# First attention: the mask added by VectorE's fused add-and-minimum, and a new order of work within a unit

**Profile.** One profiled execution on the slowest core, in us unless ns is written; L12 is line 12 of the kernel. 1 busy time (PEld: TensorE's weight loads), 2 busy tenths in 40 slices (PEclk: granted clock), 3 DMA queues, 4 the chain that ended last, 5 costly groups with the idle time before them and its releaser, 6 DMA issues. The chain is left out here.

```text
span 1771.7 us, 37876 instructions
## 1 busy us (share of the span) xinstructions
PE 1548.9 (87%) x13283; PEld 1234.1 (70%) x13374; DVE 1227.7 (69%) x2335; ACT 887.0 (50%) x1879; POOL 1001.4 (57%) x738
## 2 busy tenths in 40 slices
PE   3799999999968866899999999874699999999996
PEld 2577677777646654565656665464599999999996
DVE  3478877777767862888888888848755565655653
ACT  1566666666643324555555554320156555565553
POOL 3776766767404531555555555600277777777774
PEclk8899999999989987999999999955799999999998
DMA  6546555564410014343443434076177777777774
GB/s 210 165 132 192 166 162 183 140 194 136 140 53 2 0 41 107 87 108 95 102 103 93 112 92 107 23 277 233 66 202 220 208 212 219 208 221 219 203 224 111
DMA packets 113211, 255.59 MB, mean 144 GB/s; under 512 B 12480, under 2 KB 72128, under 8 KB 106880
## 3 DMA queue, kind: packets, MB, share of 16 engines
q1 hardware_dynamic: 72432, 151.31, 29.2%
q0 software_dynamic: 37440, 102.26, 21.1%
q10 hardware_dynamic: 3280, 1.25, 0.3%
HBM read 193.70 MB, written 61.08 MB: 144 GB/s over the span
## 5 line engine op out<-in xcount | busy, mean ns | idle before, releaser
L1102 POOL TENSOR_TENSOR c_pr<-c_pr,c_rden 128x1024 f32<-128x1024 f32 x128 | 247.5, 1934 | 246.4 <-DVE c_rden L1152 246.4
L1927 PE MATMUL e_ps_y<-e_w_high,e_hT 128*128 128x256 f32 x1248 | 231.6, 285 | 10.8 <-DMA e_w_low<-weights_low,low_at 10.7
L1911 PE MATMUL e_ps_h<-e_rowsT,e_w_high 128*128 128x256 f32 x1248 | 238.3, 284 | 1.6 <-DMA e_w_low<-weights_low,low_at 1.6
L336 ACT ACTIVATE a_pr<-a_ps_s,a_nmx 128x256 f32<-128x256 f32 x512 | 202.3, 492 | 56.2 <-DVE a_nmx L475 56.2
L1744 ACT ACTIVATE e_h<-e_ps_h,e_b_now 128x256 f32<-128x256 f32 x312 | 129.4, 465 | 167.8 <-PE e_ps_h L1911 151.5
L1133 DVE TENSOR_REDUCE c_mxb<-c_ps_s 128x64 bf16<-128x1024 f32 x128 | 152.8, 1194 | 85.8 <-PE c_ps_s L1254 82.6
L1911 PEld LDWEIGHTS e_ps_h<-e_rowsT,e_w_high 128*128 128x128 f32 x1248 | 200.9, 192 | 2.0 <-issue 2.0
L1927 PEld LDWEIGHTS e_ps_y<-e_w_high,e_hT 128*128 128x128 f32 x1248 | 191.3, 189 | 14.5 <-issue 14.1
L1802 POOL DMA_INDIRECT e_w_low<-weights_low,low_at x156 | 163.3, 1047 | 61.3 <-issue 35.4
L1848 DVE TENSOR_TENSOR e_hT<-e_h,e_hT 128x512 fp32r<-128x512 f32 x156 | 108.5, 696 | 111.4 <-ACT e_hT L1752 110.7
L1027 ACT ACTIVATE c_pr<-c_ps_s 128x1024 f32<-128x1024 f32 x128 | 131.3, 1026 | 99.8 <-PE c_ps_s L1263 98.3
(11 more groups left out here) (225 smaller groups left out, 3367.3 us busy)
## 6 DMA issues: line engine op xcount, KB each, us to landing
a_w_whole<-in_w SPq DMA_DIRECT2D x16, 1024.0 KB, 7.4
weights_low<-a_w_low SPq DMA_DIRECT2D x16, 1024.0 KB, 5.5
w<-in_w SPq DMA_DIRECT2D x8, 2048.0 KB, 22.5
k_parts<-a_k_parts SPq DMA_DIRECT2D x16, 384.0 KB, 2.6
q_parts<-a_q_parts SPq DMA_DIRECT2D x16, 384.0 KB, 3.7
a_k_stacked<-k_parts SPq DMA_DIRECT2D x16, 384.0 KB
a_q_stacked<-q_parts SPq DMA_DIRECT2D x16, 384.0 KB, 4.7
k_parts<-c_k_parts SPq DMA_DIRECT2D x16, 384.0 KB, 2.6
```

Of the source, the lines that this page charges most:

```text
L336: last = act.activation(pr[:, par, QT * i + t, :], ps_s[:, par, i, t, :], ACT.Exp, bias=nmx[:, par, QT * i + t:QT * i + t + 1], scale=-1.0)
L1102: pool.tensor_tensor(pr[:, i, qs, :], pr[:, i, qs, :], rden[:, (2 * i + u) % DENS, :].unsqueeze(2).to_broadcast([P, HQ, H]), ALU.mult)\
L1911: last = pe.matmul(ps_h[:, f, :], w1_pair((w_high, w_low)[a], p)[:, c, P * (f % 2):P * (f % 2 + 1)], rowsT[b][:, c, :], start=c == 0 and ( ...
L1927: last = pe.matmul(ps_y[:, t, :], hT[a][:, p % 2, i, P * t:P * (t + 1)], w2_pair((w_high, w_low)[b], p)[:, i, :], start=p == 0 and t == 0 ...
```

**Timings so far.**

| | us |
|---|---|
| median of 3 runs | 1777.46 |
| lowest to highest | 1774.29 to 1777.77 |
| the profiled execution's own time | 1773.61 |
| its span in the profile | 1771.7 |
| TensorE busy (matmuls) | 1548.9 (87%) |
| VectorE busy | 1227.7 (69%) |
| GpSimd busy | 1001.4 (57%) |
| ScalarE busy | 887.0 (50%) |

**Computes.**

```python
Q = (query @ Wq.T + bq).reshape(b, s, 16, 16).transpose(0, 2, 1, 3)
K = (key @ Wk.T + bk).reshape(b, s, 16, 16).transpose(0, 2, 1, 3)
V = (value @ Wv.T + bv).reshape(b, s, 16, 16).transpose(0, 2, 1, 3)
scores = jnp.einsum('bhqd,bhkd->bhqk', Q, K) / jnp.sqrt(jnp.float32(D_K))
scores = jnp.where(mask == 0, -jnp.inf, scores)
attn = jax.nn.softmax(scores, axis=-1)
x = jnp.einsum('bhqk,bhkd->bhqd', attn, V)
x = x.transpose(0, 2, 1, 3).reshape(b, s, D_MODEL)
return x @ Wo.T + bo
...
x = x + _L0_xattn_ref(_layernorm(x, axis=-1), ctx_1024, ctx_1024, mask, ...)
```

**Patch.**

- The mask matmul is gone, and with it the identity and the mask in bfloat16. The mask is kept in float32.
- VectorE's minimum over a head (one instruction of 128x512) becomes two fused instructions of 128x256. Each adds the mask to the scores from PSUM, writes the sum to SBUF (`masked`, two units deep), and gives the minimum of the row. ScalarE's exponential reads that sum instead of PSUM.
- The scores have one PSUM bank for each of the two heads instead of two, so the scores of a head wait for the minimum of the same head of the unit before. The bank that is won becomes a second step bank: steps xnT, k, the first half of the turned results and onT use the first, q, v, the second half and y use the second.
- TensorE makes the scores of unit u + 2 first, then the step, then turns both heads; before, scores and turning alternated, head by head, after the step. VectorE takes the minima of unit u + 2 first and copies the turned numerators last; before, the other way round. ScalarE does the numerators ahead of xnT.
- Steps q and k move from units 0 and 1 to units 1 and 2, so that units 0 to 7 hold one step each. The steps ahead of the first batch are ordered to match.

```diff
-        mask_b = sb("mask_b", [P, QT, S], BF16)
-        ident_b = sb("ident_b", [P, P], BF16)
+        mask_f = sb("mask_f", [P, QT, S])
+        masked = sb("masked", [P, 2, 2, QT, S])
...
-        ps_step = ctx.enter_context(nc.psum_tensor("a_ps_step", [P, 512], F32))
+        ps_step = [ctx.enter_context(nc.psum_tensor(f"a_ps_step{i}", [P, 512], F32)) for i in range(2)]
         ps_o = ctx.enter_context(nc.psum_tensor("a_ps_o", [P, 512], F32))
-        ps_s = ctx.enter_context(nc.psum_tensor("a_ps_s", [P, 2, 2, QT, S], F32))
+        ps_s = ctx.enter_context(nc.psum_tensor("a_ps_s", [P, 2, QT, S], F32))
         ps_t = ctx.enter_context(nc.psum_tensor("a_ps_t", [P, 2, QT, S], F32))
...
             def step_xnT(b):
                 act.wait_ge(xnT_ps, b + 1)
-                act.activation(xnT[:, :, :], step4, ACT.Copy).then_inc(xnT_ready, 1)
+                act.activation(xnT[:, :, :], step4[0], ACT.Copy).then_inc(xnT_ready, 1)
 
             def step_k(b):
                 act.wait_ge(k_ps, b + 1)
-                k.take(act, b, step4, bk)
+                k.take(act, b, step4[0], bk)
 
             def step_q(b):
                 act.wait_ge(q_ps, b + 1)
-                q.take(act, b, step4, minus_bq, -SCALE)
+                q.take(act, b, step4[1], minus_bq, -SCALE)
 
             def numerators(b, u, par):
                 n = b * U + u
                 for i in range(2):
                     act.wait_ge(nmx_ready, 2 * n + i + 1)
                     for t in range(QT):
-                        last = act.activation(pr[:, par, QT * i + t, :], ps_s[:, par, i, t, :], ACT.Exp,
+                        last = act.activation(pr[:, par, QT * i + t, :], masked[:, par, i, t, :], ACT.Exp,
                                               bias=nmx[:, par, QT * i + t:QT * i + t + 1], scale=-1.0)
...
                     if not (last and u == U - 1):
                         numerators(b, u + 1, (u + 1) % 2)
                     if u == 0 and ahead:
+                        step_xnT(b + 2)
+                    if u == 1 and ahead:
                         step_q(b + 2)
-                    if u == 1 and ahead:
+                    if u == 2 and ahead:
                         step_k(b + 2)
                     if u == 6 and not first:
                         act.wait_ge(onT_ps, b)
-                        act.activation(onT[:, :, :], step4, ACT.Copy).then_inc(onT_ready, 1)
+                        act.activation(onT[:, :, :], step4[0], ACT.Copy).then_inc(onT_ready, 1)
                     act.wait_ge(t_ps, 2 * (b * U + u) + 2)
                     act.activation(prT[:, u % 4, 1, :, :], ps_t[:, 1, :, :], ACT.Copy).then_inc(prT_act, 1)
...
                 if not isinstance(b, int) or n >= 2:
                     dve.wait_ge(pr_ready, 2 * (n - 1))
                 for i in range(2):
-                    rows = slice(QT * i, QT * (i + 1))
                     dve.wait_ge(s_ps, 2 * n + i + 1)
-                    dve.tensor_reduce(nmx[:, par, rows], ps_s[:, par, i, :, :], AX.X, ALU.min).then_inc(nmx_ready, 1)
+                    dve.sem_inc(scores_seen, 1)
+                    for t in range(QT):
+                        last = dve.tensor_tensor_reduce(out=masked[:, par, i, t, :], in0=ps_s[:, i, t, :], in1=mask_f[:, t, :],
+                                                        scale=1.0, scalar=3e38, op0=ALU.add, op1=ALU.min,
+                                                        accum_out=nmx[:, par, QT * i + t:QT * i + t + 1])
+                    last.then_inc(nmx_ready, 1)
...
-                    dve.wait_ge(t_ps, 2 * (b * U + u) + 1)
-                    dve.tensor_copy(prT[:, u % 4, 0, :, :], ps_t[:, 0, :, :]).then_inc(prT_dve, 1)
+                    if not (last and u >= U - 2):
+                        minima(b, u + 2, u % 2)
                     if u == 3 and not last:
                         step_v(b + 1, 1 - par)
                     if u == 4 and not first:
...
                         step_back(b - 1, 1)
                     if u == 7 and not first:
                         step_y(b - 1)
-                    if not (last and u >= U - 2):
-                        minima(b, u + 2, u % 2)
+                    dve.wait_ge(t_ps, 2 * (b * U + u) + 1)
+                    dve.tensor_copy(prT[:, u % 4, 0, :, :], ps_t[:, 0, :, :]).then_inc(prT_dve, 1)
                     if u % 2 == 0 and not (first and u == 0):
 
                         dve.wait_ge(o_ps, b * (H // G) + u // 2)
...
-            def step_k(b, par, bank_free):
+            def step_k(b, par):
                 pe.wait_ge(ctx_in[par], (b - par) * 8 + 16)
-                if bank_free:
-                    pe.wait_ge(*bank_free)
+                if not isinstance(b, int) or b > 0:
+                    pe.wait_ge(xnT_ready, b + 1)
                 for m in range(KC):
-                    last = product(step4[:, m, :], lambda c: wk[:, c, P * m:P * (m + 1)], lambda c: ctxT[:, par, c, :], KC)
+                    last = product(step4[0][:, m, :], lambda c: wk[:, c, P * m:P * (m + 1)], lambda c: ctxT[:, par, c, :], KC)
                 last.then_inc(k_ps, 1)
 
-            def step_q(b):
+            def step_q(b, bank_free):
+                pe.wait_ge(*bank_free)
                 pe.wait_ge(xnT_ready, b + 1)
                 for m in range(KC):
-                    last = product(step4[:, m, :], lambda c: wq[:, c, P * m:P * (m + 1)], lambda c: xnT[:, c, :], KC)
+                    last = product(step4[1][:, m, :], lambda c: wq[:, c, P * m:P * (m + 1)], lambda c: xnT[:, c, :], KC)
                 last.then_inc(q_ps, 1)
...
                     q.wait_stacked(pe, b, par)
                     k.wait_stacked(pe, b, par)
-                pe.matmul(ps_s[:, u % 2, i, :, :], ident_b[:, :], mask_b[:, :, :], start=True, stop=False)
+                n = b * U + u
+                if not isinstance(b, int) or n >= 1:
+                    pe.wait_ge(nmx_ready, 2 * n + i - 1)
                 for t in range(QT):
-                    last = pe.matmul(ps_s[:, u % 2, i, t, :], q.stacked[:, par, 2 * u + i, P * t:P * (t + 1)],
-                                     k.stacked[:, par, 2 * u + i, :], start=False, stop=t == QT - 1)
+                    last = pe.matmul(ps_s[:, i, t, :], q.stacked[:, par, 2 * u + i, P * t:P * (t + 1)],
+                                     k.stacked[:, par, 2 * u + i, :], start=True, stop=True)
                 last.then_inc(s_ps, 1)
...
-            step_k(0, 0, None)
+            step_k(0, 0)
+            pe.wait_ge(k.taken, 1)
+            step_xnT(0)
             step_v(0, 0, (k.taken, 1))
-            pe.wait_ge(v_ready, 1)
-            step_xnT(0)
-            step_q(0)
-            pe.wait_ge(q.taken, 1)
+            step_q(0, (v_ready, 1))
             step_xnT(1)
-            step_q(1)
-            step_k(1, 1, (q.taken, 2))
-            pe.wait_ge(setup, 3)
+            step_q(1, (q.taken, 1))
+            step_k(1, 1)
...
             def body(b, par, first, last, ahead):
                 for u in range(U):
+                    for i in range(2):
+                        if u < U - 2:
+                            scores(b, u + 2, par, i)
+                        elif not last:
+                            scores(b + 1, u + 2 - U, 1 - par, i)
                     if u == 0 and ahead:
                         if first:
                             pe.wait_ge(k.taken, 2)
-                        else:
-                            pe.wait_ge(upd_ready, b)
-                            pe.wait_ge(v_ready, b + 1)
                         step_xnT(b + 2)
                     if u == 1 and ahead:
-                        step_k(b + 2, par, (q.taken, b + 3))
+                        step_q(b + 2, (q.taken, 2) if first else (upd_ready, b))
+                    if u == 2 and ahead:
+                        step_k(b + 2, par)
                     if u == 3 and not last:
-                        step_v(b + 1, 1 - par, (k.taken, b + 3) if ahead else (upd_ready, b))
+                        step_v(b + 1, 1 - par, (q.taken, b + 3) if ahead else (upd_ready, b))
                     if u == 4 and not first:
-                        step_back(b - 1, 1 - par, 0, (v_ready, b + 2) if not last else (upd_ready, b))
+                        step_back(b - 1, 1 - par, 0, (k.taken, b + 3) if ahead else (on_ready, 2 * b - 2))
                     if u == 5 and not first:
-                        step_back(b - 1, 1 - par, 1, (on_ready, 2 * b - 1))
+                        step_back(b - 1, 1 - par, 1, (v_ready, b + 2) if not last else (upd_ready, b))
                     if u == 6 and not first:
-                        step_onT(b - 1, (on_ready, 2 * b))
+                        step_onT(b - 1)
                     if u == 7 and not first:
                         step_y(b - 1)
                     for i in range(2):
                         turn(b, u, i)
-                        if u < U - 2:
-                            scores(b, u + 2, par, i)
```

(72 more changed lines are left out.)

**Effect.** Change in run time: +1.1%.

| | before | after |
|---|---|---|
| median, us | 1775.96 (4 runs) | 1796.07 (4 runs, 1789.39 to 1800.79) |
| ratio to before | 1 | 1.0112, 95% interval 1.0082 to 1.0141 |
| span of the profiled execution, us | 1771.7 | 1787.6 |

The kernel became 1.1% slower. The profiled execution of the kernel after is the fastest of its four, 15.9 us longer than that of the kernel before; 13.9 us of this lie in the first attention, though TensorE has lost its mask matmuls: the first instruction of ScalarE in the next phase starts at 540.09 us instead of 526.20.

The account below looks back on a forecast made before the run. TensorE was taken as the bound, VectorE about level after the change: 26.2 plus 0.7 is 26.9 us a batch, 1.7 less, times 15.5 batches 26 us, less 2 or 3 for the start: 23 us, so 1754 us, in 1725 to 1786.

Parts of the forecast that it names:

- TensorE gets 3.4 us a batch shorter: First attention: one mask matmul of 0.21 us less per head, 16 heads a batch, leaving TensorE about 25.2 us.
- A head costs VectorE 0.85 to 1.17 us instead of 0.68, because of the second operand and a possible accumulator read: First attention's minima: each 128x512 minimum becomes two 128x256 instructions, adding 2.7 to 7.8 us a batch; middle 0.93 a head.
- VectorE needs 26.2 us a batch: First attention: middle of 24.9 to 30 us a batch, making VectorE the second bound, about level with TensorE.
- The rival that the prediction named: Accumulator adds a small instruction to every fused operation; VectorE about 30 us a batch, kernel about 1797 us; slower 0.20.
- The row update costs a stand of 0.7 us a batch: Last unit of a batch: TensorE stands about 0.7 us while VectorE does the row update with its 1606 ns addition.
- The clock: First attention: TensorE was read as busy 27.91 of 28.6 us at full clock; no term for a lower clock.
- The new order evens out the rest: First attention: minima ahead of the copy and one step per unit with two step banks even out the rest; no size.
- Two score banks instead of four: First attention: scores of a unit wait for the minima of the unit before; no separate size given.
- One reading of the prediction: First attention was taken to fill about the first 515 of 1771.7 us.

**Why the prediction was wrong.**

The forecast was 1754 us, 1.2% faster; measured were 1796.07 against 1775.96, 1.1% slower, beyond the range's end of 1786.

**The main cause.** The change shortened TensorE's work until the end of each batch, VectorE's row update with the minima behind it, became what TensorE waits for, and the update came to lie under GpSimd's split of the experts' weights. VectorE's instructions there are held while GpSimd runs: the addition, the row copy and a copy of 128x4 take about 1.1, 1.2 and 1.9 us, where unheld they take 0.68, 0.43 and 0.17. The next minima come late, and TensorE stands 3.4 to 4.9 us in each of nine batches in a row, from the fourth update on (the updates number the batches, one at the end of each). In one of them its granted clock, at full until 264.0 us, is half from there to 270.8 us. That this is the cause is shown by the cut of GpSimd's split to 8 of 1024 columns: without that work the changed kernel took 1748.99 us and the kernel before 1770.93. So the change is worth 22 us where nothing collides, and costs 20 us where it does. In the kernel before, where TensorE did not wait for the row update, the same collision was nearly free: taking the split away there gained 0.3%.

The Trainium skill, SBUF — State Buffer, in the section Who interferes with whom, says that VectorE and GpSimd share one pair of ports, held for a whole instruction, and that VectorE's copies in a two-port mode, as well as instructions with two SBUF inputs beside a GpSimd instruction that reads SBUF, need it, while others do not. The traces agree: the 128x4 copy ends at 264.63 us, when a GpSimd subtraction of 128x1024 does by its mean duration, and the same two copies written as reductions took 0.69 and 0.16 us in the middle of GpSimd's work.

Point by point:

- *TensorE gets 3.4 us a batch shorter.* Right. It was busy 27.9 us a batch before; in the changed kernel without GpSimd's split it was busy 24.4 us where the clock stayed full. With the fused instruction alone in the old order it was 25.4 us.
- *A head costs VectorE 0.85 to 1.17 us instead of 0.68, because of the second operand and a possible accumulator read.* Too dear. The accumulator read is there, as an instruction of 81 ns, but it overlaps the next one: fused instructions start 0.345 us apart, 0.69 us a head, against 0.64 before where minima followed one another. Without GpSimd's split VectorE was busy 21.30 us a batch in the kernel before and 22.65 in the changed one: the fused instructions add 1.35 us a batch, where the sum had 4.0.
- *VectorE needs 26.2 us a batch.* The number is near the measured 25.66 by luck. Its own work is 22.65 us; the other 3 us is VectorE held by GpSimd. The rival that the prediction named, a dear accumulator that takes VectorE to 30 us a batch and the kernel to 1797 us, hits the measured 1796.07 by luck in the same way: its mechanism did not occur.
- *The row update costs a stand of 0.7 us a batch.* This is the step that failed. The stand is 3.4 to 4.9 us. Even with nothing held, in the changed kernel without GpSimd's split, it is 1.2 to 1.6 us, 0.5 to 0.9 us more than forecast; the rest is the hold. The trace of the kernel before had the addition at 1606 ns, which is the same hold on one instruction, and it was taken as the price of the instruction; unheld it is 0.68 us. Had it been seen as a collision, the question would have been where the new order puts GpSimd's work. It moved: ScalarE starts to take q, which GpSimd waits for, 4.4 us behind the start of VectorE's update (a_upd) before and 12.0 us behind it after (q's step is one unit later and runs behind the stand), and the next split of the weights starts 0.3 us ahead of the update instead of 5.4 us. Before, the two copies fell into GpSimd's wait for q; now they fall into the split.
- *The clock* was not in the sum. In the changed kernel without GpSimd's split, two batches with the same work on VectorE and ScalarE took 28.4 us at a mean clock of 0.94 and 26.2 us at 1.00; TensorE was busy 26.20 and 24.44 us for the same matmuls, so 1.8 of the 2.2 us is the low clock and 0.4 a longer stand. With matmuls of 5.3 us a batch put ahead of the scores, where TensorE had stood, the clock stayed at 1.00 and a batch took 29.8 us instead of 30.7. The Trainium skill, TensorE: Matmul & The Clock Gate, in the section on HAM oscillation, describes a kernel that waits once in every tile and so starts every tile at the low clock. The traces agree in the changed kernel, where the clock falls once in each of the eleven batches from the second update on.
- *The new order evens out the rest.* Open. The fused instruction alone, in the old order, took 1778.88 us, no faster than before: what TensorE lost in work came back as idle time. The row update was held there as well (3.9 us for its three instructions instead of 1.3), but TensorE's waits were many, none over 0.8 us, and half of them stood ahead of steps that share one bank. Whether the old order would gain without GpSimd's split was not tried; the new one does, and it loses with the split.
- *Two score banks instead of four* tie TensorE closer to the minima, but they are not the cause by themselves: with four score banks and one step bank the changed kernel still took 1782.78 us, 13 us less than with two and two and 7 more than the kernel before, and the wait moved to the turning.

A sum by the rows of a late batch: 3.5 us less work for TensorE, 1.7 us back by the slower q step and turning, 3.8 us more idle, makes 2.1 us more a batch, to rounding (30.7 against 28.6). Five of the eight batches from the fourth update to the twelfth have a longer low clock (a mean of 0.89 or 0.90 instead of 0.94). Over all eight, with 24.4 us a batch as TensorE's work at full clock, 28 us of TensorE's work went, the low clock gave 18 us of it back, and 28 us of idle time came on top: 18 us in all, which turned the lead of 4.4 us at the fourth update into the lag of 13.3 us at the twelfth.

One reading of the prediction was off without touching its sum: in the kernel before the first attention lasts until 524 us and not 515.

Left open: how much the other held instruction, the addition, costs the kernel by itself; with only the two copies freed the kernel took 1771.65 us, a gain of 24 us on the changed kernel, and TensorE still stood 1.4 to 2.1 us where the addition was not held and 3.3 us or a little more where it took 2.33 and 2.40. That the new place of the q and k steps is what moved GpSimd's work is read from the two timelines and was not tried alone. Why the fused instruction alone gained nothing in the old order is open too.

**What to carry to other kernels.**

When one instruction of a shape takes several times its best in the same trace, ask what held it before using its mean as a price, and ask where the change will move the other party. Work that is off the path today, here the row update, becomes the path when the bounding engine gets shorter; here VectorE's copies between SBUF tiles beside a busy GpSimd were cheaper as reductions over an axis of length one (0.69 us instead of 1.21 for the rows, though a copy that nothing holds takes 0.43). A wait on TensorE can cost more than itself: the matmuls behind it may run at half clock.

**What the hardware showed beyond what was expected.**

- A VectorE copy of 128x4 in float32 took 1.92 us beside GpSimd's element-wise instructions of 128x1024, and 0.16 us as a reduction at the same place.
- A fused add-and-minimum of 128x256 with one operand in PSUM starts 0.345 us after the one before; its accumulator read of 81 ns overlaps the next one.
- The clock can fall behind a short stand: in the changed kernel without GpSimd's split its mean was 0.94 in a batch with a stand of 1.59 us for the minima, and 1.00 in the next, with one of 1.17. But an earlier batch with a stand of 1.65 us kept 1.00, so the length of the stand alone does not decide it.
